# Adding twenty of the kept units by load, VectorE add and store, instead of by DMA adds

**Profiler page.** The page is one execution under the profiler, slowest core; times in us unless marked ns, Lnnn a source line. Parts: engine busy times, 40 slices in busy tenths (PEclk is TensorE's granted clock), DMA queues, the critical chain, the costliest instruction groups (busy, mean ns, idle before and its releaser), DMA issues. The chain is left out here.

```text
span 2325.5 us, 29874 instructions
## 1 busy us (share of the span) xinstructions
PE 1446.4 (62%) x8164; PEld 1121.4 (48%) x8164; DVE 1177.1 (51%) x5384; ACT 1050.7 (45%) x2993; POOL 1818.4 (78%) x1462
## 2 busy tenths in 40 slices
PE   2466666666676663433333333279998889988783
PEld 1344444444444442333333333246776777777562
DVE  4366545665565555756555566434443333334441
ACT  2557552222222222222222222269876666667892
POOL 7788778777777777888888888777778887876787
PEclk9788877888888875555555555589999999999997
DMA  8954444544454456766666666456655555555799
GB/s 303 349 105 104 102 90 94 110 106 99 100 114 95 103 116 197 194 171 168 165 173 159 180 152 164 85 141 177 152 103 98 101 89 93 95 101 91 134 233 141
DMA packets 312841, 322.51 MB, mean 139 GB/s; under 512 B 211020, under 2 KB 215378, under 8 KB 312676
## 3 DMA queue, kind: packets, MB, share of 16 engines
q1 hardware_dynamic: 177556, 229.36, 30.6%
q0 software_dynamic: 120416, 65.25, 26.1%
q10 hardware_dynamic: 14704, 26.00, 3.4%
HBM read 175.56 MB, written 144.91 MB: 138 GB/s over the span
## 5 line engine op out<-in xcount | busy, mean ns | idle before, releaser
L987 PE MATMUL bank<-h_e,same 128*128 128x64 f32 x1960 | 344.2, 353 | 397.9 <-DVE same L633 396.1
L987 PEld LDWEIGHTS bank<-h_e,same 128*128 128x128 f32 x1960 | 332.3, 266 | 405.8 <-ACT h_e L930 403.9
L463 POOL DMA_INDIRECT got<-in_x,x_rows x352 | 341.8, 971 | 108.7 <-issue 103.4
L474 POOL DMA_INDIRECT out<-sums,dst_row x196 | 311.4, 1589 | 91.0 <-issue 89.5
L474 POOL DMA_INDIRECT agg_sums<-sums,dst_row x196 | 316.0, 1612 | 68.6 <-issue 58.6
L474 POOL DMA_INDIRECT att_sums<-sums,sum_row x196 | 309.9, 1581 | 67.9 <-issue 59.8
L1084 PE MATMUL bank<-catT,w 128*128 128x512 f32 x490 | 265.3, 624 | 57.3 <-ACT catT L949 54.6
L961 ACT ACTIVATE area<-area,shift,rstd 128x64 f32<-128x64 f32 x784 | 269.4, 430 | 0.5 <-DVE shift L792 0.5
L1097 PEld LDWEIGHTS bank<-w2r,gT 128*128 128x128 f32 x1568 | 207.8, 195 | 90.9 <-issue 68.3
L855 ACT COPY sums<-bank 128x256 f32<-128x256 f32 (+1 forms) x147 | 55.4, 377 | 424.5 <-PE bank L987 323.0
L463 POOL DMA_INDIRECT big<-agg_sums,src_key x196 | 190.3, 971 | 64.0 <-issue 58.2
(11 more groups left out here) (134 smaller groups left out, 2738.6 us busy)
## 6 DMA issues: line engine op xcount, KB each, us to landing
att_sums<-work SPq DMA_DIRECT2D x49, 552.5 KB, 20.5
area<-att_sums SPq DMA_DIRECT2D x49, 544.0 KB, 4.7
agg_sums<-work SPq DMA_DIRECT2D x49, 520.0 KB, 2.9
key_row<-key_dram ACTq DMA_DIRECT2D x98, 256.0 KB, 4.6
x_dram<-area SPq DMA_DIRECT2D x49, 512.0 KB, 2.8
area<-x_dram SPq DMA_DIRECT2D x97, 256.0 KB, 4.5
area<-agg_sums SPq DMA_DIRECT2D x97, 256.0 KB, 4.8
area<-in_x SPq DMA_DIRECT2D x48, 512.0 KB, 3.5
```

Source lines behind the costliest of these rows:

```text
L463: pool.indirect_dma_start(out=to, out_offset=None, in_=table, in_offset=bass.IndirectOffsetOnAxis(ap=row, axis=0)).then_inc(s, 16)
L474: pool.indirect_dma_start(out=table, out_offset=bass.IndirectOffsetOnAxis(ap=row_of(j), axis=0), in_=values[:, j, :], in_offset=None, comp ...
L987: ins = T.matmul(to[:, i * width:(i + 1) * width], same[b % 2][:, pieces(j) + i * P:pieces(j) + (i + 1) * P], values[:, j, :], start=(j == ...
```

**Old kernel.**

- median of 3 runs: 2324.63 us (2324.07 to 2329.21)
- profiled execution: 2327.18 us
- its span: 2325.5 us
- busy: PE, VectorE, ScalarE, GpSimd: 62%, 51%, 45%, 78%
- GpSimd's queue, SP's and ScalarE's queue: 26.1%, 30.6% of 16 engines

**Reference program.**

```python
h = relu(layernorm(x))
x = x + attention(h, src, dst)     # per edge exp(q.k), segment sums by src, both divided
h = relu(layernorm(x))
def sage(h, Wl, b, Wr):            # mean over the incoming edges
    ssum = segment_sum(h[src], dst)
    cnt = segment_sum(ones, dst)
    return where(cnt > 0, ssum / max(cnt, 1), 0) @ Wl + b + h @ Wr
out = x + sage(relu(sage(h, W1l, b1, W1r)), W2l, b2, W2r)
```

**Patch.** The first 20 kept units (24 to 43) leave GpSimd's list. In SP's loop, from step 77 on, each step also loads one of these units' rows of `out` into a ring of four buffers (`got`, free by then); the first load waits for all scatters. VectorE adds the block to the kept unit in `slots`, one a step from step 79 on, behind that step's `output`, and SP stores the sum over the rows of `out`. GpSimd adds units 73 to 97 as before and spreads the other 29 kept ones among them.

```diff
+BACK = 20
@@
+        BACK_FROM = DIRECT + KEPT + NX - X_AHEAD
@@ sync
+            def load_back(j):
+                if j == 0:
+                    sp.wait_ge(scattered, 64 * (OUT + ROUNDS))
+                if j >= NB:
+                    sp.wait_ge(back_added, j - NB + 1)
+                sp.dma_start(got[j % NB][:], unit_of(out, DIRECT + j)).then_inc(back_in[j % NB], 16)
+
+            def store_back(j):
+                sp.wait_ge(back_added, j + 1)
+                sp.dma_start(unit_of(out, DIRECT + j), slots[:, j, :]).then_inc(back_out, 16)
@@ the loop over s
                 if s + X_AHEAD < ALL:
                     load_x1(s + X_AHEAD)
-            sp.wait_ge(kept_out, 16 * KEPT)
+                j = s - BACK_FROM
+                if 0 <= j - 3 < BACK:
+                    store_back(j - 3)
+                if 0 <= j < BACK:
+                    load_back(j)
+            for j in range(ALL - BACK_FROM - 3, BACK):
+                store_back(j)
+            sp.wait_ge(kept_out, 16 * (KEPT - BACK))
+            sp.wait_ge(back_out, 16 * BACK)
@@ gpsimd
-                for t in range(2 * f, min(2 * f + 2, KEPT)):
-                    add(DIRECT + t, slots[:, t, :], kept_out)
+                for t in range((KEPT - BACK) * f // LAST, (KEPT - BACK) * (f + 1) // LAST):
+                    add(DIRECT + BACK + t, slots[:, BACK + t, :], kept_out)
@@ vector
+            def add_back(j):
+                dve.wait_ge(back_in[j % NB], 16 * (j // NB + 1))
+                V.tensor_tensor(slots[:, j, :], slots[:, j, :], got[j % NB][:], ALU.add).then_inc(back_added, 1)
@@ the loop over s, behind output, message and equal
+                if 0 <= s - BACK_FROM - 2 < BACK:
+                    add_back(s - BACK_FROM - 2)
+            for j in range(ALL - BACK_FROM - 2, BACK):
+                add_back(j)
```

**Estimate beforehand.** GpSimd's issue bounds the end; without 20 adds (37 us) the compute takes over: 2289.5, three adds (5.6) and a landing (7.4) give 2302.5. Some 5 us for a full DMA makes 2307 us, range 2297 to 2321.

**Outcome.** The kernel needs nearly the same time, 0.29% less.

The kernel takes 2319.66 us, against 2326.82 us before (medians of 20 runs each). The ratio is 0.9971, with a 95% interval of 0.9963 to 0.9979: 7.2 us faster, where 17.6 us (2324.63 - 2307) were forecast. The profiled execution after took 2316.15 us, the span is 2314.4 us.

What follows compares the result with a forecast made beforehand.

Steps and rivals of the forecast that it cites:

- The bound: End of the kernel: GpSimd's 74 adds, issued 1.86 us apart, set it; with 54, issued by 2281, the compute takes over.
- the DMA term: Last stage: 20 adds give back 35 us, 40 plain transfers take 30 to 40; charge expected, some 5 us.
- The forecast's own way to the other side: Last stage: DMA already full, 40 us against 35, late agg_sums loads hold compute; end near 2331 us; chance of slower 0.07.
- ScalarE as busy: Stretches before VectorE's last output, over at 2289.5: ScalarE busy 19.1 to 19.6 of 20 us.
- VectorE's wait for the first blocks: Near 2186: first row block's load, issued about 2187, takes some 7 us; costs the compute up to 5 us.

**Why the prediction was right in direction and too large in size.**

**The bound was named rightly.** The forecast said that GpSimd's 74 issues, 1.86 us apart, set the end, and that without twenty of them the compute would take over, some 22 us earlier. With the twenty units left out altogether the kernel took 2306.35 us, 22.7 us under the 2329.09 us of the kernel before on that chip. (By the ratio, 0.9917, it was 19.3 us.) After the change GpSimd indeed waits 28.2 us for VectorE's outputs.

**The step that failed is the size of the DMA term.** The forecast saw that the sum of DMA time does not fall and that the DMA was at its highest share, and still charged "some 5 us" for it. The measured charge is 12.9 us: the stretch from GpSimd's first add to the end is 145.2 us before, 136.6 us with the change, and 123.7 us without the twenty units (21.5 us of gain, 12.9 given back). The ratios agree: 0.9971 with the change, 0.9917 without the units, 12.6 us of 2326.82; the interval of the second (0.9892 to 0.9942) makes that 7 to 18 us. The compute carries it: the last 19 outputs of VectorE take 103.0 us without the units and 115.2 us with the change. The forecast's own way to the other side, late `agg_sums` loads that hold the compute, is what happened, but it put the end near 2331 us, later than before the change, and the charge stayed below the gain of 21.5 us.

**The main cause of what is missing is that the new transfers travel through DMA engines that are already full, so that the loads which the compute needs land late.** The share stood at 1.14 from 2200 to 2280 us before, and stands at 1.12 to 1.13 after. The loads of `agg_sums` issued from 2178 to 2230 us landed after 7.5 us (median; at most 7.7) before and after 11.3 us (at most 16.4) with the change. Moving only an eighth of the bytes, with every instruction, wait and packet kept, brought the kernel to 2308.51 us (ratio 0.9911), by the ratio as fast as leaving the units out. With GpSimd's 29 remaining adds of kept units left out, the new loads landed after 3.5 us in place of 8.3, and the kernel took 2301.80 us.

**In the trace of the change the whole charge is paid in the first five units.** There the outputs take 43.6 us with the change, 31.1 us without the twenty units and 33.0 us before. The 14 outputs behind them take 71.6 us with the change, 71.9 us without the units and 71.5 us before, though most of the new transfers travel beside them. The kernel before had a sign of it: the forecast read ScalarE as busy 19.1 to 19.6 of 20 us ahead of the end, but from 2200 to 2220 it was 15.94, and the first five outputs took 33.0 us where the undisturbed pace of 5.19 us makes 26.0. In the first stretch GpSimd issues its adds one after another, 1.86 us apart; from 2219 on it waits for VectorE. That this is why the later transfers cost nothing is an argument, not shown: no run here began the new transfers later. The traces of the three other kernels with all of the transfers (blocks unread, six buffers, ScalarE's queue) have a second late output after 2245 us, 11.7, 9.6 and 14.2 us behind the one before it, so the delay need not stay at the start.

**VectorE's wait for the first blocks is where the loss shows, not what makes it.** The forecast gave it up to 5 us; the first wait was 6.12 us and the first five together 22.7 us. Yet with the blocks loaded and stored but not read, the kernel took 2319.04 us (ratio 0.9962), and with six buffers and the add two steps later 2317.90 us (0.9952). In both VectorE's wait was gone and TensorE's transposes, which read the loads of `agg_sums`, waited instead, up to 7.3 and 8.6 us at a time. What the wait costs alone is at most a few us, and the intervals of these ratios (0.9947 to 0.9977, 0.9939 to 0.9966) overlap that of the change (0.9963 to 0.9979).

**It is not the place of the new transfers in SP's queue either.** With the same loads and stores issued by ScalarE the kernel took 2323.66 us (0.9979), no better, and an issue on SP's queue took 10.21 us, though ScalarE's own issues took at most 1.14 us. The Trainium skill, on the page "DMA: Bandwidth & Descriptors" (section "Issuing engines are not separate DMA queues"), says that transfers started by different engines run on the same 16 DMA engines and interleave there, and that a second issuer saves only issue time. This trace agrees: with the transfers on another queue, the DMA share from 2200 to 2240 us was 1.12 to 1.13 as with the change, and two outputs were 16.6 us apart (2203.59 and 2220.21).

Left open is how much of the 12.9 us is bytes and how much the order of the first few blocks. With an eighth of the bytes, the ratios put all of it on the bytes, but the one trace only 7.7 us, with 18.3 us of waits at VectorE still in it. Why that run could wait so long and be that fast was not followed further.

**What to carry to other kernels.**

When work is taken from an engine's issue and put into plain transfers, add up DMA time for both sides, and look at the DMA share of that very stretch. Where it is flat at its highest value, added transfers can make somebody's load late: here 10.5 MB in place of 5.2 MB of adds cost 12.9 us, and a gain of 21.5 us at the old bottleneck shrank to 8.6 us. Look also for where in the stretch the delay is: in the trace of the change all of it was in the first five units, and at the same share the later ones lost nothing. When a reader waits for a late load, first try it without the reader: if the wait reappears at another engine, the place of the reader is not the cause.

**What the runs showed of the hardware.**

- The issue of an x load on SP's queue took 0.33 to 0.34 us in the last stage before the change, with the DMA share at 1.14. It took up to 6.55 us after the change, up to 4.49 us with the twenty units left out, and up to 11.07 us when ScalarE's queue carried the new transfers; ScalarE's own issues took at most 1.14 us then. So a queue can be held at issue while another is not, and a full DMA alone does not hold it. It was slow where SP issued its transfers close together; what sets the limit is not shown.
- From 2200 to 2280 us the DMA moved 201 to 236 GB/s before and 249 to 305 GB/s after, at nearly the same share (1.14 and 1.12 to 1.13). Adds cost more of the DMA per byte: GpSimd's queue had 70.5% for 19.96 MB and SP's 22.4% for 10.57 MB before. So a stretch's GB/s does not tell whether the DMA is full.
- A share at its highest value does not by itself make the compute late: after the change it was 1.13 from 2226 to 2257 us, and VectorE's outputs came 5.0 to 5.2 us apart there, the undisturbed pace.
